# Edge convolution on one core: the second product tile by tile, in two halves of the TensorE array

**Profile.** One profiled execution on the slowest core, in us unless ns is written; L12 is line 12 of the kernel. 1 busy time (PEld: TensorE's weight loads), 2 busy tenths in 40 slices (PEclk: granted clock), 3 DMA queues, 4 the chain that ended last, 5 costly groups with the idle time before them and its releaser, 6 DMA issues.

```text
span 3886.6 us, 78391 instructions
## 1 busy us (share of the span) xinstructions
PE 3121.3 (80%) x16318; PEld 1713.6 (44%) x16627; DVE 2600.9 (67%) x7920; ACT 955.2 (25%) x3840; POOL 2923.5 (75%) x3040
## 2 busy tenths in 40 slices
PE   3200079999999999999999999999999999999920
PEld 2100045555555555555555555555555555555510
DVE  5210068777777777777777777777777777777731
ACT  4420012222222222222222222222222222222200
POOL 6777777777777777777777777777777777777766
PEclk8555589999999999999999999999999999999965
DMA  9995033333333333333333333333333333333332
GB/s 367 370 415 220 27 85 96 90 93 92 90 94 92 90 93 93 90 94 92 89 95 92 90 94 92 90 95 90 90 96 90 90 93 92 90 90 96 96 88 50
DMA packets 249647, 444.05 MB, mean 114 GB/s; under 512 B 100932, under 2 KB 105913, under 8 KB 238547
## 3 DMA queue, kind: packets, MB, share of 16 engines
q1 hardware_dynamic: 91956, 221.18, 17.6%
q0 software_dynamic: 98480, 104.31, 12.9%
q10 hardware_dynamic: 58729, 113.53, 8.0%
HBM read 221.01 MB, written 217.71 MB: 113 GB/s over the span
## 4 chain that ended last, share of the span: by engine, by line
SPq 45%; issue 14%; DMA 14%; DVE 12%; POOL 8%; PE 6%; DVEq 0%; ACT 0%; POOLq 0%; ACTq 0%
SPq L337 34%; SPq L389 8%; DMA a_edges<-rows 8%; DMA a_fill<-a_edges 5%; POOL rows L462 5%; PE ps_g L775 5%; DVE state L1028 3%; DVE a_fill L997 3%; DVE dst_all L1057 3%; POOL a_rows L518 2%; DVE rows L1066 2%; SPq L411 1%; PE ps_m L794 1%; DVE rows L1014 1%; SPq L368 1%
## 5 line engine op out<-in xcount | busy, mean ns | idle before, releaser
L462 POOL DMA_INDIRECT rows<-b_table,src_idx x2717 | 2616.0, 963 | 829.2 <-issue 822.8
L775 PE MATMUL ps_g<-shared,dst_all 128*128 128x512 bf16 x11124 | 2504.6, 379 | 16.5 <-issue 0.4
L775 PEld LDWEIGHTS ps_g<-shared,dst_all 128*128 128x128 bf16 x11433 | 1106.6, 98 | 1212.8 <-issue 4.0
L997 DVE SCALAR_TENSOR_TENSOR a_fill<-a_fill,keep 128x64 f32<-128x64 f32 x3125 | 879.0, 281 | 796.2 <-DMA a_fill<-a_edges 773.3
L1028 DVE SCALAR_TENSOR_TENSOR state<-state,keep,ps_m 128x64 f32<-128x64 f32 x3125 | 863.4, 276 | 85.9 <-PE ps_m L794 39.9
L622 ACT ACTIVATE dst_all<-ident_h,key_octet 128x128 f16<-128x128 f16 x309 | 123.6, 400 | 2157.8 <-DVE state L1028 2142.9
L794 PE MATMUL ps_m<-w_diag,zt 128*128 128x128 f32 x3126 | 429.6, 285 | 145.6 <-ACT zt L655 139.1
L632 ACT ACTIVATE dst_all<-ps_g,dst_all 128x64 f32<-128x64 f32 x2472 | 539.2, 343 | 0.0
L794 PEld LDWEIGHTS ps_m<-w_diag,zt 128*128 128x128 f32 x3126 | 379.1, 192 | 278.4 <-ACT zt L655 268.5
L785 PE MATMUL ps_t<-ident,rows 128*128 128x128 f32 x1563 | 224.0, 274 | 245.5 <-DVE rows L1014 245.5
L785 PEld LDWEIGHTS ps_t<-ident,rows 128*128 128x128 f32 x1563 | 191.4, 141 | 305.8 <-DVE rows L1014 246.1
(11 more groups left out here) (123 smaller groups left out, 471.9 us busy)
## 6 DMA issues: line engine op xcount, KB each, us to landing
rows<-b_table SPq DMA_DIRECT2D x7296, 0.2 KB
a_edges<-rows SPq DMA_DIRECT2D x80, 1250.0 KB, 14.5
a_fill<-a_edges SPq DMA_DIRECT2D x312, 320.0 KB
states<-state ACTq DMA_DIRECT2D x312, 320.0 KB
rows<-b_table ACTq DMA_DIRECT2D x5376, 0.2 KB
rows<-b_table,src_idx POOLq DMA_INDIRECT x2717, 2.4
a_fill<-b_table ACTq DMA_DIRECT2D x12, 256.0 KB, 8.5
shared<-in_x_dram SPq DMA_DIRECT2D x5, 560.0 KB
```

The costliest lines, as they stand in the source:

```text
L462: nc.gpsimd.indirect_dma_start(out=rows[:, c % RING, t * C:(t + 1) * C], out_offset=None, in_=b_table, in_offset=at(src_idx[:, q % SRC_RIN ...
L775: last = nc.tensor.matmul(ps_g[:, half, :], key_is[:, half, g, :], table[:, g, t, :], start=(g, t) == (0, 0), stop=g == PAGES - 1)
L997: nc.vector.scalar_tensor_tensor(here, before, flag(c, 0, t), here, ALU.mult, ALU.add).then_inc(fill_step, 1)
```

**Old kernel.**

| | before |
|---|---|
| median of 3 runs | 3883.24 us (3880.62 to 3886.99) |
| profiled execution, its own time | 3888.35 us |
| its span | 3886.6 us |
| granted TensorE clock, mean | 0.921 |
| busy TensorE / weight loads | 3121.3 us (80%) / 1713.6 us (44%) |
| busy VectorE | 2600.9 us (67%) |
| busy ScalarE | 955.2 us (25%) |
| busy GpSimd | 2923.5 us (75%) |

**Computes.**

```python
x_i = x[dst]
x_j = x[src]
feat = jnp.concatenate([x_i, x_j - x_i], axis=-1)
h = jnp.maximum(feat @ W1 + b1, 0.0) @ W2 + b2
out = jax.ops.segment_max(h, dst, num_segments=x.shape[0])
# 12,500 nodes, 64 channels; the node rows are h = relu(layernorm(x)), and the layer's result is added to x
```

**Patch.** Before, two tiles (128 rows of `zt`: two times 64 channels) went into one product with a block-diagonal matrix of 128 x 128 that holds W2 twice, and gave 128 columns. Now each tile is a product of its own: 64 rows of `zt` (lanes 0 to 63 for an even tile, 64 to 127 for an odd one) are the stationary operand, and the 64 x 64 copy of W2 in the same lanes moves. Even tiles write PSUM bank 0 of `ps_m`, odd tiles bank 1; before, the bank went by the group of tiles. VectorE reads the messages from the new places, and waits before the first maximum of a chunk for both groups, where it waited for each group in turn.

```diff
--- before.py
+++ after.py
@@ -754,8 +754,6 @@
             pe.wait_ge(a_ready, NJ // 4)
             pe.wait_ge(b_ready, NJ // 4)
 
-            w2_pair = w2_diag[:, :, :].rearrange("p h n -> p (h n)")
-
             def turn_keys(c):
 
                 n = pick_number(c)
@@ -790,9 +788,12 @@
                     pick(c + PICK_AHEAD, range(PAGES_FIRST))
                 for g, n in groups(tiles):
                     pe.wait_ge(relu_done, c * GROUPS + g + 1)
-                    for a, m in pairs(n):
-                        last = nc.tensor.matmul(ps_m[:, g, a * C:(a + m) * C], zt[0:m * C, g, a * C:a * C + P],
-                                                w2_pair[0:m * C, 0:m * C], start=True, stop=True)
+                    for a in range(n):
+                        t, h = g * GROUP + a, a % 2
+                        lanes = slice(h * C, (h + 1) * C)
+                        last = nc.tensor.matmul(ps_m[:, h, t // 2 * C:(t // 2 + 1) * C],
+                                                zt[lanes, g, (a - h) * C:(a - h) * C + P],
+                                                w2_diag[lanes, h, :], start=True, stop=True)
                     last.then_inc(messages, 1)
                 if picks_in(c + KEYS_AHEAD):
                     turn_keys(c + KEYS_AHEAD)
@@ -1017,16 +1018,14 @@
             def maximum(c, t):
 
                 half = c % 2
-                g, r = divmod(t, GROUP)
-                if r == 0:
-                    dve.wait_ge(messages, c * GROUPS + g + 1)
                 if t == 0:
+                    dve.wait_ge(messages, c * GROUPS + len(groups(tiles_of(c))))
                     before = state[:, 1 - half, W - C:W]
                 else:
                     before = state[:, half, (t - 1) * C:t * C]
                 dve.wait_ge(max_step, c * CHUNK + t + 1)
                 nc.vector.scalar_tensor_tensor(state[:, half, t * C:(t + 1) * C], before,
-                                               flag(c, 1, t), ps_m[:, g, r * C:(r + 1) * C],
+                                               flag(c, 1, t), ps_m[:, t % 2, t // 2 * C:(t // 2 + 1) * C],
                                                ALU.min, ALU.max).then_inc(max_step, 1)
 
             def split_keys(q):
```

**Estimate beforehand.** The prediction took GpSimd to bound the kernel: 0 from GpSimd and -1 to +3 us from the last chunks gave 3,885 us, range 3,876 to 4,085 us.

**Effect.** New time over old: 0.9981, so close to no change.

The changed kernel took 3873.99 us in the median of 11 runs (3871.69 to 3877.85); the kernel before, in 11 runs beside it, 3881.05 us. The ratio is 0.9981, with a 95% interval of 0.9973 to 0.9989: faster by 7 us, or 0.19%. The profiled execution took 3876.15 us for a span of 3874.4 us. The profiled execution of before (3888.35 us) was longer than any of those eleven, so the two spans lie 12.2 us apart where the medians lie 7 us apart.

A forecast was written before the change was run, and what follows sets the result against it.

The forecast's parts named there:

- GpSimd's gathers set the end: GpSimd's row gathers, scatters and result gathers: 3,703 us of a 3886.6 us span; the chunk loop ends just as the last gathers arrive.
- The change touches neither GpSimd nor any transfer, so GpSimd contributes 0: GpSimd's gathers, 2616.0 us of work and 829.2 us of gaps before: claimed to add 0 us to the time.
- VectorE now waits for both groups before its first maximum, but its fills stand before that: VectorE at the start of a chunk's maxima: waits for both message groups, with its fills ahead of that; no separate size given.
- The message stage stays near 1.2 to 1.5 us if both halves work side by side: TensorE's message stage per chunk, 1.38 us before: near 1.2 to 1.5 us if array halves run in parallel, held likelier.
- It ends slower, near 4,060 us, if the loads of the halves follow each other: TensorE's weight loads in sequence: 1.1 us more per chunk, 0.45 us absorbed, about 4,060 us in all; chance of slower 0.40.
- A growth on TensorE goes into its wait for the rectified rows; a shorter stage lengthens that wait: TensorE's wait before the message stage, 139.1 us: absorbs growth up to about 0.45 us per chunk, lengthens if the stage shortens.

**Why the prediction was wrong, and what it had right.**

The change made the kernel faster by 7 us (0.9981, interval 0.9973 to 0.9989); the prediction said 3,885 us, no change, and its range began at 3,876 us. **The cause of the gain is a wait of VectorE that fell away, 72 ns per chunk, which moved VectorE's adds against GpSimd's gathers, so that gathers were held for less time: 2605.3 us in all instead of 2616.0.** (These are two profiled executions 12.2 us apart; the medians are 7 us apart.) With that wait alone changed, and the old products, the kernel gained the same (0.9981); with the new products alone it gained nothing that could be told from none (0.9995, 0.9986 to 1.0004). In the two kernels that have that wait (before, and the new products alone) 4 gathers each start in the first 41 ns of an add of 512 columns and are not held; in the two without it (changed, and the wait alone changed) there are 33 and 34.

- *GpSimd's gathers set the end.* Right. The span is the gathers' time plus some 1270 us in six of the eight kernels measured, over a range of 25 us in the gathers; in the other two, with the shortest gathers, the loop ends later than they do.
- *The change touches neither GpSimd nor any transfer, so GpSimd contributes 0.* This is the step that failed. It took the 963 ns of a gather as fixed. The rows gave a mean; the single gathers in the timeline are 0.94 us where VectorE's adds do not meet their start, and 1.41 us where one starts 0.09 us into an add. A change on VectorE alone thus reaches GpSimd without any semaphore between them, and no wait in the profile names it: it stands as busy time of GpSimd. The term given as 0 measured -10.7 us between the two profiled executions.
- *VectorE now waits for both groups before its first maximum, but its fills stand before that.* Right as far as it goes: VectorE waited 73.2 us in all for messages instead of 39.9, and no time followed from it. But the diff also removes the wait before the ninth maximum. The prediction gave that wait, which was always satisfied long before, no term; it took 72 ns (380 to 308 ns from one maximum to the next).
- *The message stage stays near 1.2 to 1.5 us if both halves work side by side.* Right: 1.33 us after 1.38, with twenty loads in the 1.19 us that ten took. The Trainium skill, TensorEngine Tiling (Array Packing), section Key Properties, says that different tiles can load weights and multiply in parallel; the trace agrees, at 0.053 us per load ((1.19 - 0.188) / 19) against 0.11 us before, with single loads as long as they were (188 and 192 ns).
- *It ends slower, near 4,060 us, if the loads of the halves follow each other.* Twenty loads took the time of ten, so the 1.1 us per chunk never came.
- *A growth on TensorE goes into its wait for the rectified rows; a shorter stage lengthens that wait.* The stage got 0.05 us shorter and the wait yet fell, from 139.1 to 99.1 us, and to 103.0 us with the products alone. The picks behind the stage start 0.06 us later than they did, counted from the stage's start, so TensorE's part did grow, by some 17 us over 313 chunks, and the wait took that in. The rest of the fall was not traced; no time followed from it.

That adds hold gathers was tested apart from the change: with the adds of a chunk as one of 640 columns the kernel took 15.6 us more and its gathers 14.4 us more; with five of 128 columns the gathers took 24.9 us less. The Trainium skill, SBUF — State Buffer, section Who interferes with whom, states that a VectorE instruction with two SBUF inputs contends with a GpSimd instruction that reads SBUF. The trace agrees: a gather, whose row numbers lie in SBUF, started 0.09 us after such an add and took 0.47 us more. That it is the reading of these numbers that waits was not tried.

Why a shift of 70 ns gave a gain is in part read from the traces. A gather that is held until 0.56 us after the add's start loses 70 ns less when the add comes 70 ns earlier. Some 40 gathers that started 30 to 80 ns ahead of an add in before come to lie just behind its start, and there they are let through: in the changed kernel 33 gathers start up to 30 ns after an add and take 0.94 us, and the add gives way (721 to 762 ns instead of 684). Worked out from the starts in the trace before, that is an estimate of 5 us of the 11.0 us by which the loss near the adds fell. By the same estimate a shift of 100 ns would have put these gathers where they are held, and the loss up by 5 us.

What stays open is the rest of the size, and the other direction. Satisfied waits added to the old kernel, which put the adds 69 and 99 ns later, cost 5.8 and 4.0 us, where the same estimate gives less than 1 us; that they grow with the length of VectorE's work alone is not what these two show, but their intervals do not rule it out. A gain of this kind is in any case not the wait's price times the chunks (72 ns x 312 = 22 us, which was not seen): it hangs on where these instructions happened to fall, and so in part on luck. Nor is there much more along this way as the kernel stands: with five narrower adds and gathers 24.9 us shorter the time fell by 8.8 us only, and GpSimd waited 24.29 us at the end for the loop, where it had waited 13.35.

**What to carry to other kernels.**

Where an engine works from start to end without a wait, look at the spread of its instructions' times, not only at their mean: when some take 1.41 us instead of 0.94, see what the other engines did at their start. If one of them holds them, as VectorE's adds did here, its timing is on the path although no semaphore joins the two. Beside GpSimd's gathers, narrow VectorE adds of two SBUF operands were cheaper than wide ones: five of 128 columns left the gathers 24.9 us shorter than 512 and 128 did, one of 640 made them 14.4 us longer. When a diff moves a wait, count the waits on each engine's chain before and after, satisfied ones too.

**What the runs showed of the hardware that was not expected.**

- A gather of 128 rows that starts while an add of 512 columns with both operands in SBUF runs is held until about 0.56 us after that add's start; one that started before the add is not touched (0.94 us).
- Between the two there is an edge some 30 to 40 ns after the add's start. All gathers that start in the add's first 31 ns, and some up to 41 ns, keep their 0.94 to 0.96 us (102 in six kernels), and the add takes 721 to 762 ns instead of 684; the first that is held starts 32 ns after the add and takes 1.47 us. A second add gives way alike: with a gather at 2515.86 us in the changed kernel, 0.61 us after the first add, the two took 0.94 us instead of 0.89.
- A satisfied wait on a second semaphore costs VectorE 69 to 72 ns between two maxima; a third wait on the same instruction added 29 ns.
- Fp32 products of 64 rows in two halves of the array, into two PSUM banks, take twice the instructions in the same time: 20 in 1.33 us, 10 in 1.38 us. The weights of the product of 128 rows that follows are loaded 1.26 us after the stage's start, where it was 1.11 us.
